# Decay products of two row quarters alternate into two PSUM banks, in units of three and three channels; the loop holds six steps

## The diff under test

The 128 channels are cut into 21 units of six and one of two. A unit's six are three of one quarter and three of the quarter two further on; `fill` alternates between the two, and the three of the first go to the end of one PSUM bank, the three of the second to the start of the next. A quarter now holds interleaved channels: the first half of the channels (66, `W0`) lies in quarters 0 and 2, the second (62) in quarters 1 and 3. The rows of dt and A are stored padded to 132 channels (`DPAD`) and loaded in pieces of three channels; `load_dt` issues three DMAs for each quarter, and two quarters are loaded together. As 22 units don't divide into three buffers, the turn of the buffers moves from step to step, and the loop holds six steps instead of two. The order of the other work on SyncE, TensorE and ScalarE is shifted accordingly, and some waits on stores are gathered at the head of a step.

```diff
-UNITS = [7, 7, 6, 6, 6, 7, 7, 6, 6, 6, 7, 7, 6, 6, 6, 6, 6, 5, 5, 5, 5]
+UNITS = [6] * 21 + [2]
 NU = len(UNITS)
-UB = 10
+UB = NU // 2
+W0 = 6 * UB
+DPAD = 6 * NU
...
-        def unit_ring(u):
-            at = u % 3 * 1024
-            return psf[:, at:at + UNITS[u] * GT]
+        def unit_ring(u, turn):
+            at, n = (u + turn) % 3 * 1024 + 512, UNITS[u] * GT
+            return psf[:, at - 3 * GT:at - 3 * GT + n] if UNITS[u] == 6 else psf[:, at - n:at]
...
-                with loop(0, 13) as i:
-                    for u in range(2):
-                        run(i * 2 + (NG * L + 3 + u), (3 + u) % 2, L, None)
-                for g in range(29, NG):
-                    run(NG * L + g, g % 2, L, g)
+                with loop(0, 4) as i:
+                    for u in range(6):
+                        run(i * 6 + (NG * L + 3 + u), (NG * L + 3 + u) % 6, L, None)
+                for g in range(27, NG):
+                    run(NG * L + g, (NG * L + g) % 6, L, g)
...
+            def role(ap, q):
+
+                return ap[:, q % 2 * W0:(q % 2 + 1) * W0].rearrange("r (u j) n -> r u j n", j=6)[:, :, q // 2 * 3:q // 2 * 3 + 3]
...
             def load_dt(s, q):
                 row = sp.snap(s)
-                rows = dt_home[ds(row, 1), :, 32 * q:32 * q + 32, :].rearrange("o r d t -> o r (d t)")
-                sp.dma_start(dtr[32 * q:32 * q + KD - 1, :], rows.broadcast_to([3, 6, 32 * GT])).then_inc(dtr_ld[q], 16)
+                rows = role(dt_home[ds(row, 1)].rearrange("o r d t -> (o r) d t"), q).rearrange("r u j t -> r u (j t)")
+                for k in range(3):
+                    sp.dma_start(dtr[32 * q + 6 * k:32 * q + 6 * k + 6, :], rows).then_inc(dtr_ld[q], 16)
...
                     load_drive(s + 1, 3)
                     load_drive(s + 1, 4)
-                    sp.wait_ge(filled, s * NU + (NU + units_to(96)))
-                    if fresh:
-                        load_a(L + 1, 2)
-                    load_dt(s + 1, 2)
+                    sp.wait_ge(filled, s * NU + (NU + UB))
+                    for q in (0, 2):
+                        if fresh:
+                            load_a(L + 1, q)
+                        load_dt(s + 1, q)
...
-            def fill(s, L, u):
-
-                if first_of(u) % 32 == 0:
-                    pe.wait_ge(dtr_ld[first_of(u) // 32], s * 16 + 16)
-                    pe.wait_ge(aw_ld[first_of(u) // 32], 16 * L + 16)
+            def fill(s, turn, L, u):
+
+                half = u // UB
+                if u % UB == 0:
+                    for q in (half, half + 2):
+                        pe.wait_ge(dtr_ld[q], s * 48 + 48)
+                        pe.wait_ge(aw_ld[q], 16 * L + 16)
                 pe.wait_ge(scanned, s * NU + (u - 2 + NU))
-                at = u % 3 * 1024
-                for j in range(UNITS[u]):
-                    q, d = (first_of(u) + j) // 32, (first_of(u) + j) % 32
-                    lhs, rows = aw[32 * q:32 * q + KD, d, :], dtr[32 * q:32 * q + KD, d * GT:(d + 1) * GT]
-                    lo, hi = j * GT, (j + 1) * GT
-                    for x0, x1 in ((lo, min(hi, 512)), (max(lo, 512), hi)):
-                        if x0 < x1:
-                            mm = nc.tensor.matmul(psf[:, at + x0:at + x1], lhs, rows[:, x0 - lo:x1 - lo], start=True,
-                                                  stop=True)
+                ring_u = unit_ring(u, turn)
+                for j in range(min(3, UNITS[u])):
+                    for k in range((UNITS[u] + 2) // 4):
+                        q, i, at = half + 2 * k, u % UB * 3 + j, (3 * k + j) * GT
+                        mm = nc.tensor.matmul(ring_u[:, at:at + GT], aw[32 * q:32 * q + KD, i, :],
+                                              dtr[32 * q:32 * q + KD, i * GT:(i + 1) * GT], start=True, stop=True)
                 mm.then_inc(filled, 1)
```

More of the change, by code:

```diff
@@ L84, in bass_vit_tower @@
         dtx_home = home("dtx_home", [STEPS, 2, 128, GT])
-        dt_home = home("dt_home", [STEPS, 6, 128, GT], BF16)
+        dt_home = home("dt_home", [STEPS, 6, DPAD, GT], BF16)
         zx_home = home("zx_home", [STEPS, 128, 7, GP])
@@ L88, in bass_vit_tower @@
         h_home = home("h_home", [128, HALVES * T])
-        a_home = home("a_home", [LAYERS, 18, 128, 128], BF16)
+        a_home = home("a_home", [LAYERS, 18, DPAD, 128], BF16)
+        pad_home = home("pad_home", [1, (DPAD - 128) * GT], BF16)
         wp_home = home("wp_home", [LAYERS, 128, WCOLS])
         big = sb("big", [128, 2 * HD * GT])
-        states = [big[:, b * HD * GT:(b + 1) * HD * GT] for b in range(2)]
+        states = [big[:, 0:W0 * GT], big[:, W0 * GT:2 * HD * GT]]
+        width = [W0, 2 * HD - W0]
         ring = sb("ring", [128, 2 * HD * GT])
@@ L97, in bass_vit_tower @@
         cw = sb("cw", [128, GT * RW + RW])
-        dtr = sb("dtr", [128, 32 * GT], BF16)
-        aw = sb("aw", [128, 32, 128], BF16)
+        dtr = sb("dtr", [128, 33 * GT], BF16)
+        aw = sb("aw", [128, 33, 128], BF16)
         ysb = sb("ysb", [128, 3, 128])
@@ L217, in bass_vit_tower @@
         psf = ps[:].rearrange("p b c -> p (b c)")
-        ys, px, p_cen = ps[:, 6, 0:3 * HD], ps[:, 7, 0:2 * GT], ps[:, 7, 2 * GT:3 * GT]
+        ys, px, p_cen = ps[:, 6, 0:3 * W0], ps[:, 7, 0:2 * GT], ps[:, 7, 2 * GT:3 * GT]
         p_var = px[:, 0:GT]
-        turned_to = ps[:, 6, 3 * HD:3 * HD + 2 * GP]
+        turned_to = ps[:, 6, 3 * W0:3 * W0 + 2 * GP]
         turned = turned_to.rearrange("p (s k e) -> p e s k", k=ST, e=2)
@@ L240, in units_to @@
         def units_to(d):
-            return unit_with(d - 1) + 1
+            return next(u for u in range(NU + 1) if first_of(u) >= d)
         def slot(ap, k):
@@ L296, in _ @@
             sp.sem_inc(x_st, X0)
-            sp.sem_inc(pack_st, 16)
+            for done in (pack_st, dtx_st, *part_st):
+                sp.sem_inc(done, 16)
             sp.dma_start(wtok, w_tok).then_inc(wtok_ld, 16)
@@ L322, in store_prep @@
                         row = (3 * k + i) * 2
-                        sp.dma_start(a_home[L, row:row + 2].rearrange("e d n -> d e n"),
+                        sp.dma_start(a_home[L, row:row + 2, 0:128].rearrange("e d n -> d e n"),
                                      awide[k][:].rearrange("p (e n) -> p e n", e=2)).then_inc(a_st, 16)
@@ L345, in _ @@
                         sp.dma_start(aw[32 * q + KD - 1:32 * q + KD].rearrange("p i m -> p (i m)"),
-                                     dtr[32:33, 0:32 * 128]).then_inc(init_ld, 16)
-                    sp.wait_ge(init_ld, 128)
+                                     dtr[32:33, 0:33 * 128]).then_inc(init_ld, 16)
+                    sp.dma_start(pad_home, dtr[0:1, 0:(DPAD - 128) * GT]).then_inc(init_ld, 16)
+                    sp.wait_ge(init_ld, 144)
+                    for ap, n in ((a_home.rearrange("l r d n -> (l r) (d n)"), 128),
+                                  (dt_home.rearrange("s r d t -> (s r) (d t)"), GT)):
+                        sp.dma_start(ap[:, 128 * n:], pad_home[:, 0:(DPAD - 128) * n].broadcast_to([ap.shape[0], (DPAD - 128) * n]))\
+                            .then_inc(init_ld, 16)
+                    sp.wait_ge(init_ld, 176)
                 if 2 <= gi < 2 + LAYERS:
@@ L386, in store_part @@
                 sp.wait_ge((hi_done, mid_done, lo_done)[k], r + 1)
-                sp.dma_start(dt_home[ds(row, 1), 2 * k:2 * k + 2].rearrange("o e d t -> d (o e) t"), part[k][:])\
+                sp.dma_start(dt_home[ds(row, 1), 2 * k:2 * k + 2, 0:128].rearrange("o e d t -> d (o e) t"), part[k][:])\
                     .then_inc(part_st[k], 16)
@@ L438, in _ @@
                     load_bc(0, 0)
-                    sp.wait_ge(dtx_st, 16)
+                    sp.wait_ge(dtx_st, 32)
                     for k in range(SLOTS):
@@ L442, in _, with run @@
                     for k in range(3):
-                        sp.wait_ge(part_st[k], 16)
+                        sp.wait_ge(part_st[k], 32)
                     for q in range(4):
                         load_dt(0, q)
-            def run(s, par, L, g):
+            def run(s, phase, L, g):
+                par, turn = phase % 2, phase % 3
                 has_post, tail_post, has_pre, prev_pre = stages(s)
@@ L459, in run @@
                 if more:
-                    sp.wait_ge(b_ready, s * 8 + 4)
-                    need(sp, cw_ready, s)
+                    for done in (pack_st, dtx_st, *part_st):
+                        sp.wait_ge(done, s * 16 + 48)
+                    load_drive(s + 1, 0)
+                if has_post:
+                    need(sp, o_mm, s - 1)
+                if more:
                     load_bc(s + 1, 1 - par)
                 if has_post:
-                    need(sp, o_mm, s - 1)
                     load_zx(s - 1)
[L467 to L472, removed]
-                    if fresh:
-                        load_a(L + 1, 0)
-                    load_dt(s + 1, 0)
                 if g == 29 and L + 1 < LAYERS:
@@ L517, in run @@
```

(114 more changed lines are left out.)

16 lines of the change are left out of this document (3 added, 13 removed).

## The program it belongs to

```python
dt = softplus(xc @ dw + db)
A = -exp(alog)
def step(h, inp):
    xt, dtt, Bt, Ct = inp
    h = exp(dtt[..., None] * A) * h + (dtt * xt)[..., None] * Bt[:, None, :]
    y = einsum('bdn,bn->bd', h, Ct) + dvec * xt
    return (h, y)
```

## The kernel as it stood

| | before |
|---|---|
| time of the runs | 6842.8 us (6824.26 to 6845.26) |
| profiled execution: time / span | 6854.12 us / 6852.3 us |
| TensorE matmul busy | 5980.8 us (87%), 97,840 matmuls |
| VectorE busy | 5082.5 us (74%) |
| GpSimd busy | 4691.4 us (68%) |
| ScalarE busy | 3636.2 us (53%) |
| granted TensorE clock, mean | 0.881 |
| DMA: packets / bytes / mean rate | 610,720 / 1438.81 MB / 210 GB/s |

### Profiler output for the unedited kernel

How to read it: one execution, slowest core, us unless ns; L and a number is a source line. 1 busy time by engine, 2 the same in 40 slices (tenths; PEclk the granted TensorE clock), 3 DMA queues, 4 the chain that set the end, 5 groups by cost and what they waited for, 6 DMA issues and landing times.

```text
span 6852.3 us, 242724 instructions
## 1 busy us (share of the span) xinstructions
PE 5980.8 (87%) x97840; PEld 4707.1 (69%) x97840; DVE 5082.5 (74%) x4051; ACT 3636.2 (53%) x6620; POOL 4691.4 (68%) x1545
## 2 busy tenths in 40 slices
PE   6688888888998888889988888899999899879789
PEld 5576666666776676667777676777777677657577
DVE  1188888888888888889888888888888888731221
ACT  0255555555655555556555555555555555434344
POOL 0197788878888888788888888888888888500000
PEclk8788888889888989889899988888888988879889
DMA  8677777777887777778777777788777787600000
GB/s 232 178 252 231 231 235 234 234 232 249 254 248 242 238 236 239 234 246 263 242 249 241 245 241 238 244 256 255 239 242 241 245 244 238 198 8 4 15 3 4
DMA packets 610720, 1438.81 MB, mean 210 GB/s; under 512 B 197561, under 2 KB 296834, under 8 KB 598786
## 3 DMA queue, kind: packets, MB, share of 16 engines
q1 hardware_dynamic: 609682, 1423.29, 66.4%
HBM read 1296.66 MB, written 126.21 MB: 208 GB/s over the span
## 4 chain that ended last, share of the span: by engine, by line
PE 62%; DVE 17%; issue 9%; ACT 4%; POOL 3%; DMA 2%; SPq 1%; DVEq 1%; ACTq 0%; POOLq 0%
PE ps L678 22%; DVE big L1389 15%; PE ps L661 14%; PE ps L929 4%; PE ps L920 3%; PE ps L620 3%; POOL ring L1543 3%; PE ps L635 2%; PE ps L692 2%; ACT ps L1048 2%; PE ps L644 2%; PE ps L579 2%; PE ps L695 1%; PE ps L709 1%; PE ps L707 1%
## 5 line engine op out<-in xcount | busy, mean ns | idle before, releaser
L1389 DVE TENSOR_TENSOR_SCAN big<-ps,ring 128x780 f32<-128x780 f32 (+2 forms) x2688 | 4662.4, 1789 | 522.3 <-ACT ps L1048 470.4
L1543 POOL TENSOR_TENSOR ring<-ring,bcin 128x2080 f32<-128x2080 f32 x1024 | 4344.0, 4261 | 411.1 <-DMA ring<-dtx_home 408.2
L1048 ACT ACTIVATE ps<-ps 128x780 f32<-128x780 f32 (+2 forms) x2688 | 2192.5, 816 | 2363.5 <-PE ps L661 2352.5
L678 PE MATMUL ps<-big,cw 128*22 128x64 f32 x66560 | 2564.9, 305 | 21.4 <-issue 10.2
L678 PEld LDWEIGHTS ps<-big,cw 128*22 128x22 f32 x66560 | 1825.5, 118 | 289.9 <-issue 65.2
L661 PE MATMUL ps<-dtr,aw 19*128 19x130 bf16 (+2 forms) x19072 | 1583.2, 219 | 415.1 <-DVE big L1389 265.6
L661 PEld LDWEIGHTS ps<-dtr,aw 19*128 19x128 bf16 x19072 | 1094.3, 97 | 1025.9 <-DVE big L1389 486.1
L1549 POOL TENSOR_TENSOR dt<-da,dr 128x260 f32<-128x260 f32 x128 | 95.9, 750 | 635.9 <-ACT da L1027 635.8
L620 PE MATMUL ps<-pack,wl 128*128 128x130 f32 (+3 forms) x2048 | 367.7, 334 | 58.2 <-DMA pack<-x_home 32.4
L620 PEld LDWEIGHTS ps<-pack,wl 128*128 128x128 f32 x2048 | 313.7, 234 | 93.4 <-issue 27.8
L1514 DVE SCALAR_TENSOR_TENSOR ring<-ps,ring 104x128 f32<-104x128 f32 x320 | 90.1, 344 | 363.4 <-PE ps L929 363.4
(11 more groups left out here) (182 smaller groups left out, 3923.9 us busy)
## 6 DMA issues: line engine op xcount, KB each, us to landing
ring<-dtx_home SPq DMA_DIRECT2D x4096, 260.0 KB, 4.4
dtr<-dt_home SPq DMA_DIRECT2D x512, 146.2 KB
zx_home<-pack SPq DMA_DIRECT2D x128, 462.0 KB, 6.7
zxin<-zx_home SPq DMA_DIRECT2D x128, 330.0 KB, 5.1
big<-in_x SPq DMA_DIRECT2D x48, 784.0 KB, 10.1
bcin<-zx_home SPq DMA_DIRECT2D x128, 132.0 KB, 4.9
dtx_home<-dtx SPq DMA_DIRECT2D x128, 130.0 KB, 5.5
pack<-x_home SPq DMA_DIRECT2D x129, 65.0 KB, 5.0
```

The lines of the kernel that those rows point to most:

```text
L678: mm = nc.tensor.matmul(ys[32 * (st % 4):32 * (st % 4) + RW, at * HD:(at + 1) * HD], cw[:, RW * t + RW - 2 - 2 * k:RW * t + 2 * RW - 2 - 2 ...
L1048: nc.scalar.activation(unit_ring(u), unit_ring(u), ACT.Exp).then_inc(a_ready, 1)
L1389: nc.vector.tensor_tensor_scan(big[:, unit_cols(u)], unit_ring(u), ring[:, unit_cols(u)], 0.0, ALU.mult, ALU.add).then_inc(scanned, 1)
L1543: nc.gpsimd.tensor_tensor(at, at, row, ALU.mult).then_inc(b_ready, 1)
```

## Expected

The VectorE scan and the way to it through the fills were taken to set the pace; somewhat under half of the scans' 522.3 us idle time, 245 us, would go, giving 6,615 us, 8 times in 10 within 6,440 to 6,830.

## On the chip

Faster: a run takes 7.7% less time than it did.

The kernel after takes 6311.74 us (median of four runs, 6307.12 to 6313.55) against 6841.65 us before (median of four): a ratio of 0.9229, 95% interval 0.9212 to 0.9246, 530 us less.

The account below looks back on a forecast made before the run.

Parts of the forecast that it names:

- the idle time that the change could win: Loop of 128 steps: VectorE scans idle 522.3 us, 4.1 us a step, as what can be won; gain put at 245 us.
- The overlap of the fills: TensorE fills in different row groups and banks overlap: 128 a step cost about 6 us instead of 12.4, up to 800 us.
- sign that fills lie on the path: In places a fill of seven takes 0.85 us and the exponential behind it waited 2.10 us; elsewhere the fill takes 0.54.
- The other side, shredded loads that delay the drives: Fills don't overlap and smaller dt loads delay drive loads half a microsecond a step, giving 6,910 us; slower had chance 0.13.
- The extra scan: VectorE, one more scan a step: an estimated 0.1 us each, 13 us in all, columns staying the same.

## Looking back

### Why the prediction was wrong

The main cause of the gain is the order of work on TensorE and the longer loop, not the fills. Two groups of matmuls matter for the order: `turn_sums`, which turns the finished sums of a step for the gate, the VectorE multiplication that follows on them; and `dt_product`, which gives dt of a step further on. With `dt_product` moved behind `turn_sums` and the loop lengthened from two steps to six, and the old fills, units and loads, the kernel took 6363.1 us: 0.932 of the time before, where the whole change gave 0.923. The order alone took 217 us off, the loop alone 196 us.

**The step that failed: the idle time that the change could win, and what made it.** The prediction took the idle time of VectorE before the scans, 522 us, as all there was to win, ascribed it to the way through the fills, and put the gain at just under half, 245 us; 530 us were gained, more than this ceiling.

- That left out the gate's idle time, 281.9 us in a row of its own on the page. TensorE reached `turn_sums` late because `dt_product`, queued ahead of it, waited for a product of VectorE, 168 us in all. With `dt_product` moved behind `turn_sums` alone, that wait fell to 8 us, the gate's idle time to 85 us, and the kernel took 6619.1 us; in the kernel after the gate's idle time is 10 us. Put back into the kernel after, the old order took 6706.7 us. The full diff has that move, and the prediction gave it no price.
- The scans' idle time came in good part from the loop's jumps back. The trace of before shows a step of 47.5 us where a jump lies in it, 41.2 us elsewhere; 36 jumps fewer at 6.3 us make an estimated 227 us. With the longer loop alone the scans' idle time fell from 522 to 306 us with the fills as slow as before (1568 us busy), and the kernel took 6640.1 us. The prediction gave the longer loop no price.

**The overlap of the fills: right as a mechanism, mis-sized, and not what the old kernel lacked.** They do run side by side: a fill of six takes 0.35 us, and 0.51 us when all six are sent through one row group. A step's fills cost 1038.1 / 128 = 8.1 us, from 12.4. The prediction had about 6 us, "if they overlap as the sums do"; at the sums' 39 ns 128 fills would come to 4.9 us, so no row gives the 6. With the fills of the new kernel in one row group it took 6588.7 us, so there the overlap is worth 277 us; but against the old fills with the new order and loop, at 6363.1 us, the kernel after gains 51 us. The rest of the new layout gives most of the overlap's worth away; what in it does isn't settled.

The Trainium skill, "TensorEngine Tiling (Array Packing)", Key Properties, says that different tiles of the array can load weights and multiply in parallel; the 0.35 against 0.51 us agree.

Little idle time was left for the overlap to win. Busy us of the engines in 4,000 us of the loop, first with the old fills and the new order and loop, then in the kernel after:

```profile
sum 4000.00, PE 3780.55 PEld 2990.47 DVE 3716.46 ACT 2533.13 POOL 3630.70; mean PE 756.11 PEld 598.09 DVE 743.29 ACT 506.63 POOL 726.14
sum 4000.00, PE 3545.68 PEld 2686.82 DVE 3753.28 ACT 2572.31 POOL 3677.04; mean PE 709.14 PEld 537.36 DVE 750.66 ACT 514.46 POOL 735.41
```

VectorE (DVE) is busy for 93% of the time already without the new fills, and for 94% with them. TensorE's granted clock was also lower with them, 0.884 over the whole run against 0.923.

The prediction's sign that fills lie on the path was a fill of seven at 0.85 us where others take 0.54. That fill, at 3035.91 us, lies in a stretch at half the clock:

```profile
3030.00:3039.00 9.00, 8.16 (x131) 0.50 0.61 213
```

So its length came from the granted clock of 0.50, and shows nothing of what an overlap would bring.

**The other side, shredded loads that delay the drives, did not come as forecast, but the loads cost something.** Packets rose by 103,532, but GpSimd's wait for the drives fell from 408 to 170 us, and TensorE waited 30 us in all for the rows of dt. On the other hand GpSimd now also waits 139 us for the load of B, so that its idle time ahead of these products fell from 411 to 311 us only. SyncE's issuing of DMAs stands with 5% on the chain that ended last, before with 1%. Whether the smaller pieces or the new order of the loads did this was not tried. The groups of the kernel after:

```profile
L1553 POOL TENSOR_TENSOR ring<-ring,bcin 128x2080 f32<-128x2080 f32 x1024 | 4349.8, 4264 | 310.8 <-DMA ring<-dtx_home 170.1 <-DMA bcin<-zx_home 138.7
L664 PE MATMUL ps<-dtr,aw 19*128 19x130 bf16 x16384 | 1038.1, 233 | 504.3 <-DVE big L1398 409.6 <-issue 51.7 <-DMA dtr<-dt_home 30.0
```

**The extra scan** of each step, put at 13 us in all, cost nothing that shows: VectorE's busy time did not rise (5082.5 to 5036.7 us) with 128 scans more.

### What to carry to other kernels

Add up every idle row of the engine that sets the pace before naming a ceiling: here a group of 55 us busy held 282 us of idle time. Compare a loop's steps with and without the jump, since the shares of a page hide a cost that comes every second step. Where a diff moves work on an in-order queue, ask which entry there waits and what is queued behind it; that moved more here than shortening the fills by a third.

### What the runs showed of the hardware

A jump costs more than the stop itself, through the clock. Windows of the kernel before, TensorE alone (length of the window and busy us, then the granted clock, DMA share and GB/s), just before a jump, in it, after it, and later:

```profile
2869.00:2871.00 2.00, 2.00 (x52) 1.00 0.81 314
2871.00:2875.60 4.60, 0.08 (x3) 0.96 0.74 221
2876.00:2885.00 9.00, 7.41 (x73) 0.50 0.59 204
2886.50:2892.00 5.50, 5.50 (x138) 1.00 0.62 187
```

TensorE stood still for 4.6 us. In the 9 us that follow its granted clock was 0.50, the 1.2 GHz level, with a fill of seven at 0.85 us instead of 0.54. The Trainium skill, "TensorE: Matmul & The Clock Gate", What's actually happening, says that the array's clock falls to half after idleness; the rows agree. What ended the stop by the trace, and VectorE's last four scans of the step before:

```profile
2875.68 0.84 PE L661 MATMUL ps<-dtr,aw 19*128 19x130 bf16 x7 [4.60 <-DVE big L1389]
2863.60 5.88 DVE L1389 TENSOR_TENSOR_SCAN big<-ps,ring 128x650 f32<-128x650 f32 x4
```

The row names a scan, but this first fill of the new step waits in the program only for the last scan of the step before, which had ended at 2869.48 us. So TensorE was not held up by a scan; what inside a jump makes it stand still was not tried. A jump kept its price with other fills: in the kernel after, a step with a jump took 45.6 us, one without 38.3 us (medians).

Matmuls of different row groups also overlapped when three of one group stood ahead of three of the other in the program (the kernel after with this one edit took 6312.3 us): four were in work within 0.12 us and six within 0.2 us, where of the six in one row group, which took 0.51 us, the fourth was in work after 0.2 us and never more than five at once. The Trainium skill, "TensorE: Matmul & The Clock Gate", The mechanism, says that matmuls start and end strictly in program order. These counts are hard to fit to that, but as the trace doesn't say which matmul is which, the order itself isn't shown.
